# VectorE and GpSimd take two tiles of the output projection before the last half-group of attention is normalised

## What was changed

`divide` gets a parameter that says which halves it does. GpSimd used to divide both halves of the last group and then begin on the 8 tiles; now it divides the first half, does its two operations on tiles 0 and 1, divides the second half, and goes on with tile 2. VectorE used to invert the last denominators before tile 0; now it does so after tile 0.

```diff
-            def divide(g, par):
+            def divide(g, par, halves=(0, 1)):
...
-                for half in range(2):
+                for half in halves:
...
-            divide(NKV - 1, 1)
+            divide(NKV - 1, 1, (0,))
 
             for t in range(TT):
                 pool.wait_ge(z_ready, t + 1)
                 if t == 0:
-                    pool.wait_ge(oT_ready, 2 * NKV)
                     pool.wait_ge(x2_in, 16)
                     pool.wait_ge(pv_done, NKV * 16)
                 else:
...
                 nc.gpsimd.tensor_tensor(x_sb[:, t, :], x_res[:, t, :], h2[:, t, :], ALU.add).then_inc(x_added, 1)
+                if t == 1:
+                    pool.wait_ge(x_added, 2)
+                    divide(NKV - 1, 1, (1,))
+                    pool.wait_ge(oT_ready, 2 * NKV)
...
             reciprocals(NKV - 2, 1)
             reciprocals(NKV - 1, 0)
-            reciprocals(NKV - 1, 1)
...
             for t in range(TT):
                 norm_and_scale(t, t - 2 if t >= 2 else None)
+                if t == 0:
+                    reciprocals(NKV - 1, 1)
```

## The program it belongs to

```python
# attention: 32 query heads, 8 key/value heads, head dimension 16
attn = softmax(scores); out = attn @ v
y = nan_to_num((out @ sign(w_o).T) * (mean(abs(w_o), axis=1) * o_scale), posinf=1e6, neginf=-1e6)
x = x + ga * y
h = layernorm(x) * (1 + cb) + sb
...
x = x + gb * (experts(h, top 2 of softmax(h @ gate.T)) + shared_expert(h))
```

## Where the time went without the edit

| | |
|---|---|
| time, median of 3 runs | 737.52 us (737.52 to 738.42) |
| profiled execution, its own time | 739.52 us |
| its span in the trace | 738.0 us |
| TensorE busy | 662.8 us (90%) |
| VectorE busy | 495.5 us (67%) |
| ScalarE busy | 357.7 us (48%) |
| GpSimd busy | 195.5 us (26%) |
| TensorE's granted clock, mean over the span | 0.949 of full speed |

### One profiled run, no edit

The page is one execution under the profiler, slowest core; times in us unless marked ns, Lnnn a source line. Parts: engine busy times, 40 slices in busy tenths (PEclk is TensorE's granted clock), DMA queues, the critical chain, the costliest instruction groups (busy, mean ns, idle before and its releaser), DMA issues.

```text
span 738.0 us, 11226 instructions
## 1 busy us (share of the span) xinstructions
PE 662.8 (90%) x3197; PEld 313.0 (42%) x3198; DVE 495.5 (67%) x982; ACT 357.7 (48%) x451; POOL 195.5 (26%) x200
## 2 busy tenths in 40 slices
PE   3998999899999999999999999985999999999992
PEld 2563443343333333333333332333744566666540
DVE  6596579878989999999899990279151244444254
ACT  2542147666767777677676779314400033333211
POOL 3007999992001010010100100066025000000074
PEclk9899589889999999999999999998699999999997
DMA  8753121225317222162324511241315145444273
GB/s 324 293 157 86 28 59 52 80 73 201 105 36 249 73 65 89 30 246 76 94 66 141 196 30 31 73 194 57 115 57 199 44 123 163 140 144 156 86 203 138
DMA packets 37755, 88.03 MB, mean 119 GB/s; under 512 B 9632, under 2 KB 10272, under 8 KB 35680
## 3 DMA queue, kind: packets, MB, share of 16 engines
q1 hardware_dynamic: 26352, 49.40, 21.5%
q0 software_dynamic: 6912, 30.15, 11.9%
q10 hardware_dynamic: 4464, 8.13, 3.0%
HBM read 55.28 MB, written 32.11 MB: 118 GB/s over the span
## 4 chain that ended last, share of the span: by engine, by line
PE 62%; DVE 21%; issue 6%; DMA 5%; POOL 3%; ACT 2%; SPq 0%; POOLq 0%; DVEq 0%; ACTq 0%
PE ps L1137 20%; PE ps L1318 14%; PE ps L1277 14%; DVE mxh L897 13%; PE ps L1489 3%; DMA rt<-o_d 2%; PE ps L1463 2%; POOL wgu_sb L605 2%; PE ps L1304 2%; PE ps L1143 2%; PE ps L1483 1%; PE ps L1169 1%; ACT rx L703 1%; DVE tmp L981 1%; DVE rt L918 1%
## 5 line engine op out<-in xcount | busy, mean ns | idle before, releaser
L897 DVE TENSOR_REDUCE mxh<-ps 128x1 f32<-128x512 f32 x512 | 319.4, 682 | 52.1 <-PE ps L1277 46.1
L703 ACT ACTIVATE rx<-ps 128x1024 f32<-128x1024 f32 x256 | 250.6, 1022 | 104.0 <-PE ps L1304 103.4
L1277 PE MATMUL ps<-k_ring,q_ring 48*128 48x512 f32 x512 | 196.0, 474 | 17.6 <-DVE mxh L897 10.9
L1277 PEld LDWEIGHTS ps<-k_ring,q_ring 48*128 48x128 f32 x512 | 85.2, 192 | 192.8 <-DVE mxh L897 165.2
L1304 PE MATMUL ps<-q_ring,k_ring 50*128 50x512 f32 x512 | 154.6, 445 | 1.4 <-ACT rx L703 1.4
L1318 PE MATMUL ps<-rx,r 128*32 128x512 f32 x1024 | 139.7, 618 | 0.8 <-ACT rx L703 0.7
L552 POOL TENSOR_TENSOR r<-r (+1 forms) x16 | 20.4, 1273 | 282.8 <-DMA r<-inv_d 282.8
L1304 PEld LDWEIGHTS ps<-q_ring,k_ring 50*128 50x128 f32 x512 | 73.7, 191 | 16.6 <-ACT rx L703 11.6
L1080 DVE TENSOR_SCALAR r<-ps,mcol 128x128 f32<-128x128 f32 x124 | 42.2, 403 | 31.4 <-PE ps L1463 31.4
L1137 PE MATMUL ps<-wgu_sb,r 128*128 x248 | 59.1, 381 | 1.4 <-issue 1.4
L1137 PE MATMUL ps<-r,sgu_sb 128*128 128x512 f32 x128 | 57.9, 612 | 2.0 <-ACT r L730 2.0
(11 more groups left out here) (186 smaller groups left out, 590.5 us busy)
## 6 DMA issues: line engine op xcount, KB each, us to landing
r<-rows_d SPq DMA_DIRECT2D x31, 256.0 KB, 2.8
moe_d<-r ACTq DMA_DIRECT2D x31, 256.0 KB, 2.2
rows_d<-c_bc POOLq DMA_DIRECT2D x3, 2560.0 KB, 12.7
wgu_sb<-in_wgu POOLq DMA_DIRECT2D x6, 1024.0 KB, 5.8
wgu_sb<-in_wmod SPq DMA_DIRECT2D x1, 4096.0 KB, 26.7
q_ring<-q_parts_d SPq DMA_DIRECT2D x32, 128.0 KB, 2.7
o_d<-r SPq DMA_DIRECT2D x16, 256.0 KB, 2.1
r<-in_wd SPq DMA_DIRECT2D x1, 4096.0 KB, 14.1
```

Source lines behind the costliest of these rows:

```text
L703: nc.scalar.activation(probs[:, (2 * s + i) % 4, :], ps[:, 2 * i:2 * i + 2, :].rearrange("p b n -> p (b n)"), ACT.Exp, scale=DH ** -0.5).t ...
L897: V.reduce_max(mxh[:, half, at:at + 1], bank, AX).then_inc(max_read, 1)
L1277: T.matmul(bank, q_ring[rows_, par, half, i, t * P:(t + 1) * P], k_ring[rows_, par, kh * HALF:(kh + 1) * HALF], start=True, stop=True)\
```

## Measured

The kernel now needs 0.58% less time.

| | before | after |
|---|---|---|
| time, median of 15 runs | 738.37 us (736.41 to 743.84) | 735.41 us (731.57 to 739.03) |
| ratio, after to before | | 0.9942 (0.9919 to 0.9964) |
| profiled execution: its own time, span | 739.52, 738.0 us | 731.57, 730.0 us |
| GpSimd's idle time ahead of its divisions, whole run | 282.8 us | 268.0 us |

By the ratio of all runs the kernel is faster by 0.58%, about 4.3 us; the two medians alone lie 2.96 us apart. The two spans differ by 8.0 us, but not all of that is the change: the first projection matmul, ahead of which the change leaves the order of the work as it was, comes at 467.35 us before and at 463.09 us after. Those 4.26 us come from the stretch ahead of it; from there to the end it is 270.65 us before and 266.91 us after, 3.74 us less. In a second pair of traces, taken later, it is 273.73 and 267.50 us.

What follows compares the result with a forecast made beforehand. A chain of small steps, not TensorE, was taken to set the end: denominators by DMA, GpSimd's division and first tiles, then VectorE tile by tile. An earlier shared expert gave 737.5 - 6.2 = 731.3 us, range 727 to 733.5.

Steps and rivals of the forecast that it cites:

- VectorE's tile 2: In the projection stage, VectorE takes tile 2 with the first statistics at 478.4 and needs 4.7 to 5 us.
- the base from which the gain was taken: Whole kernel: the time before the change, 737.5 us, from which 6.2 us were subtracted.
- The main cause: Projection stage: GpSimd stands still 13.29 us and VectorE 3.98 us; the shared expert would start about 6 us earlier.
- The inversion isn't delayed: VectorE's tile 0 ends near 473.9, just before the last denominators land at 474.02, so their inversion and DMA aren't delayed.
- The later division is harmless to TensorE: GpSimd's second division starts some 0.6 us late, which TensorE's fifth projection tile can afford.
- The gain reaches the end: Routing, the scatter and the experts hang on the chain, so the gain of 6.2 us should reach the end.
- tile 3 (5.9 us earlier): In the projection stage, VectorE's tile 3 starts near 483.3 instead of 489.22, and the pace per tile then stays.
- The lowered clock ... most likely for the better: TensorE's pauses in this stretch get shorter, so the lowered clock there may change, most likely for the better; no size given.
- The strongest way to a slower kernel: Lowered clock moves onto the first shared tile, doubling its 7.13 us; with 1 us of routing, 739.4 us.

## Review

### Why the prediction was right in direction and wrong in size

Forecast were 731.3 us, 727 to 733.5, a gain of 6.2 us; measured were 735.41 us and a ratio of 0.9942, a gain of about 4.3 us (2.7 to 6.0). The direction and the mechanism held, the time lies outside the range. What failed is the size: one term of the sum, VectorE's tile 2, and the base from which the gain was taken.

**The main cause held, and is shown.** VectorE and GpSimd used to stand still while the last softmax denominators went out and back by DMA: GpSimd 13.29 us, VectorE 3.98 us until the first residual was added. After the change GpSimd's first two tiles fill that time, and the shared expert starts 38.05 us after the first projection matmul instead of 43.00 (38.12 and 42.47 in a second pair of traces). It is the two orders together: with the inversion moved behind VectorE's tile 0 alone, VectorE waited 6.11 us for the residual, the shared expert started at 43.23 us, and no change of the time could be seen (ratio 0.9993, 0.9952 to 1.0034). With only GpSimd's division moved behind its first two tiles it started at 41.14 us, and the time didn't move measurably (1.0009, 0.9974 to 1.0044).

**The inversion isn't delayed: right.** It was forecast that tile 0 would end just before the denominators land; the inversion begins 6.66 us after the first projection matmul, as before (6.67). In a second trace of the changed kernel VectorE was done with tile 0 early enough to wait 0.37 us for the denominators.

**The later division is harmless to TensorE: right.** TensorE's fifth tile starts 15.50 us after the first, against 14.45 before, and VectorE, busy with tile 3, takes it up only at 21.97 us, some 3 us after its end.

**The gain reaches the end: right.** From the first projection matmul to the end of the execution the kernel took 270.65 us before and 266.91 after, in the second pair of traces 273.73 and 267.50: 3.7 and 6.2 us less.

**"VectorE takes tile 2 ... and needs 4.7 to 5 us for it": too small, the first step that failed.** It took 5.74 us in both traces of the changed kernel. The forecast had counted GpSimd's tiles as slowing VectorE, but not the division that now runs beside tile 2: one operation of VectorE took 1.64 us there instead of 0.69. With the division cut to 16 of its 512 columns that operation took 0.69 us, the tile 4.79 us, and the shared expert started at 37.15 us. So of the 6.2 us forecast 4.95 were there in the first pair of traces, and 0.9 of the difference was this collision. The other 0.3 us the forecast had added between tile 3 (5.9 us earlier) and its sum (6.2 us) without a reason; none were gained there, for tile 3 came 4.94 us earlier and the shared expert 4.95.

The Trainium skill says of this, in "SBUF — State Buffer", section "SBUF: two separate sides", that VectorE and GpSimd share one pair of ports as an exclusive lock, which a VectorE operation with two SBUF inputs also needs when GpSimd reads SBUF. The trace agrees: the slowed operation reads two SBUF tensors, begins 0.24 us after the division, and ends 0.55 us behind it.

That 4.7 to 5 us would have held without the collision was partly luck. The stretch it was read from in the trace before, 484.51 to 489.22, leaves out tile 2's first operation, done ahead of the wait, and has an operation that ran slowly beside GpSimd (1.05 us):

```profile
479.86 0.68 DVE L972 TENSOR_TENSOR r<-ps,rows 128x512 f32<-128x512 f32 x1
...
485.12 1.05 DVE L980 TENSOR_SCALAR tmp<-r 128x512 int32<-128x512 f32 x1
```

After the change the first operation adds 0.59 us to the tile, and the slow one takes 0.54 us; the two nearly cancel.

**"The lowered clock ... most likely for the better": not borne out.** In the first trace after the change the granted clock was 0.50, its lower level of 1.2 GHz, when the shared expert began; its first tile took 8.59 us instead of 7.13, and the 4.95 us were 3.64 at the routing's counting matmuls. But that isn't the change's own loss: a second trace of the kernel before showed 9.84 us, and the kernel with only the inversion moved, which has the old timing, 10.16 us. The clock falls there in both orders, and by chance over more or less of the shared expert. TensorE's pauses are the likely cause: in all seven traces without added matmuls the clock fell to 0.50 ahead of the shared expert, and in the one trace with five matmuls that nobody reads put into the pauses it stayed at 1.00, the tile took 7.13 us, and the counting matmuls came at 66.40 us instead of 70.20. The strongest way to a slower kernel that was named, this clock over the first shared tile, did happen, with 1.46 and 1.88 us in the two traces instead of the 7.13 us it was priced at.

The Trainium skill, "TensorE: Matmul & The Clock Gate", section "What's actually happening", says that the throttled state is the default and activity releases it. The kernel with the five added matmuls agrees, with 1.00 where the changed kernel has 0.50.

**The base and the width of the range: the second step that failed.** The gain was taken from 737.5 us, the median of three runs that lay within 0.9 us, as if the kernel repeated that well. In larger sets its median was 738.37, 740.08 and 740.35 us, and single runs of it lay between 733.12 and 747.24 us. Much of that arises where the change doesn't act: the first projection matmul came between 462.4 and 470.2 us in the eight traces, with a granted clock of 0.85 to 0.95 between 100 and 200 us. Of the 8.0 us between the first two spans 4.26 were of that kind. Both traces of the kernel before are the late ones (467.35 and 470.17 us), but an early start there isn't put down to the change: the kernels in which only the inversion or only the division was moved reached that matmul at 464.84 and 463.75 us, and their ratios show no gain (0.9993 and 1.0009).

Of the 4.1 us between the forecast and the measured median 0.87 are the base (738.37 instead of 737.5 us) and 1.25 the stage (4.95 us instead of 6.2). The other 1.99 us are traced to no step; by the ratio, which rests on all runs, the gain is 4.3 us and the time 734.1 us, 0.7 over the 733.4 us of that base and that stage. As a ratio the forecast was 0.9916, 0.9858 to 0.9946, and the measured 0.9942 lies inside it, near its upper end.

### What to carry to other kernels

Where an engine waits for a DMA round trip, look for later work in its own queue that doesn't need the result, and move it there on every engine of the chain: one engine alone may just wait at the next hand-over, as VectorE did here for 6.11 us, and GpSimd alone brought 1.3 to 1.9 us of the 4.35 to 4.95 us that both brought in the stage. A piece of work that is moved takes its port conflicts along, so read what runs beside it at its new place. And take a span difference apart at the last point that the change can't touch before believing it, and set the width of a range by many runs, not by three that happen to agree.

### What the runs showed of the hardware that was not expected

How much pause went ahead of a fall of TensorE's clock to 0.50 differed from trace to trace. In one trace of the changed kernel it fell near 497.3 us, within the transposes, after a pause of 2.64 us ahead of them; in the other near 497.4 us, 2.2 us into that pause; with only GpSimd's division moved, where the pause ahead of the transposes was 0.40 us, near 504.0 us, 2.2 us into the pause behind them. Five matmuls of 0.9 us that nobody reads, put into the two pauses, went with a clock of 1.00 there. What came later changed too: the second batch of 32 small matmuls, which took 7.01 us in every other trace, took 5.40 us, though nothing was added there. Why the second lowered stretch shrank wasn't tested.
